# First layer of a fused two-layer kernel: order of TensorE's work in the second half of a step

## The diff under test

TensorE takes three blocks of a step earlier: the last quarter of the scores (tile l2), the router's product (l4) and the output projection (l3) now stand between the transpose of yn and the transposes of q and k (n). The waits of each block go with it. The other engines' programs are the same.

```diff
--- before.py
+++ after.py
@@ -968,6 +968,19 @@
                 if l3.exists:
                     y_normed.wait(pe, l3)
                     nc.tensor.transpose(t_ps[:, 3, :], yn[:, :], eye_sb[:, :]).then_inc(yn_transposed.sem, 1)
+                if l2.exists:
+                    scores(l2, 3)
+                if l4.exists:
+                    xnt_copied.wait(pe, n)
+                    xn1t_copied.wait(pe, l4)
+                    ynt_copied.wait(pe, l3)
+                    nc.tensor.matmul(t_ps[:, 1, 0:8], xn1t[:, l4.batch, :], rw[:, :], start=True, stop=True).then_inc(routed.sem, 1)
+                if l3.exists:
+                    ynt_copied.wait(pe, l3)
+                    rotated.wait(pe, n, 3)
+                    values_placed.wait(pe, n)
+                    gate_in_ready.wait(pe, n)
+                    nc.tensor.matmul(p_ps[:, 0:C], ynt[:, :], wo[:, :], start=True, stop=True).then_inc(out_projected.sem, 1)
                 if n.exists:
                     rotated.wait(pe, n)
                     parts_doubled.wait(pe, n)
@@ -979,19 +992,6 @@
                         last = nc.tensor.transpose(q_ps[:, i, :], xs[:, n.batch, 4 * i:4 * i + 4, :, :].rearrange("p h s d -> p (h s d)"),
                                                    eye16_sb[:, :])
                     last.then_inc(qk_transposed.sem, 1)
-                if l4.exists:
-                    xnt_copied.wait(pe, n)
-                    xn1t_copied.wait(pe, l4)
-                    ynt_copied.wait(pe, l3)
-                    nc.tensor.matmul(t_ps[:, 1, 0:8], xn1t[:, l4.batch, :], rw[:, :], start=True, stop=True).then_inc(routed.sem, 1)
-                if l3.exists:
-                    ynt_copied.wait(pe, l3)
-                    rotated.wait(pe, n, 3)
-                    values_placed.wait(pe, n)
-                    gate_in_ready.wait(pe, n)
-                    nc.tensor.matmul(p_ps[:, 0:C], ynt[:, :], wo[:, :], start=True, stop=True).then_inc(out_projected.sem, 1)
-                if l2.exists:
-                    scores(l2, 3)
                 if l1.exists:
                     maxima_ready.wait(pe, l1)
                     ynt_copied.wait(pe, l3)
```

## The program it belongs to

```python
# layer 0: windowed attention, gated by a ternary linear layer
q, k, v = split(xn @ w_attn.T)            # 16 heads of 8
q, k = rotary(q), rotary(k)
scores = where(0 <= i - j <= 64, q @ k.T / sqrt(8), -1e30)
s = (softmax(scores) @ v) @ w_proj.T
g = silu(xn @ ternary(weight).T * alpha + bias)
x = x + s * g
# layer 1: causal polynomial attention, gated by a mixture of 8 experts (top 2)
xn = layernorm(x)
s = chebyshev_linear_attention(xn)
g = silu(layernorm(top2_experts(xn, logits = xn @ router_w.T + router_b) + xn))
x = x + s * g
```

## The kernel as it stood

| what | before |
|---|---|
| device time, median of 3 (lowest to highest) | 799.55 us (799.36 to 799.61) |
| the profiled execution: its own time, its span | 796.29 us, 794.5 us |
| granted TensorE clock, mean | 0.891 of full |
| busy: PE, PEld, DVE | 603.5, 395.4, 618.7 us (76%, 50%, 78%) |
| busy: ACT, POOL | 450.5, 435.3 us (57%, 55%) |

### Profiler output for the unedited kernel

One profiled execution on the slowest core, in us unless ns is written; L12 is line 12 of the kernel. 1 busy time (PEld: TensorE's weight loads), 2 busy tenths in 40 slices (PEclk: granted clock), 3 DMA queues, 4 the chain that ended last, 5 costly groups with the idle time before them and its releaser, 6 DMA issues.

```text
span 794.5 us, 22188 instructions
## 1 busy us (share of the span) xinstructions
PE 603.5 (76%) x7035; PEld 395.4 (50%) x7097; DVE 618.7 (78%) x1579; ACT 450.5 (57%) x1115; POOL 435.3 (55%) x693
## 2 busy tenths in 40 slices
PE   1788888888887888886134689988888886585770
PEld 0466666666665655564112356655655564242330
DVE  4688888888788778875179799999999999951447
ACT  0565555555454555552022888888988894315443
POOL 3235555555455787773775345444544453777751
PEclk9999999999799999997557999999999999666665
DMA  9999999900000000000022133333333321121212
GB/s 213 363 284 286 288 288 287 282 0 0 1 0 7 17 21 17 17 19 5 33 102 65 41 107 108 107 108 107 107 118 110 109 93 44 50 53 40 54 53 66
DMA packets 126475, 80.84 MB, mean 102 GB/s; under 512 B 10936, under 2 KB 117312, under 8 KB 126400
## 3 DMA queue, kind: packets, MB, share of 16 engines
q1 hardware_dynamic: 121264, 70.89, 29.8%
q0 software_dynamic: 5136, 9.02, 4.3%
HBM read 18.85 MB, written 49.55 MB: 86 GB/s over the span
## 4 chain that ended last, share of the span: by engine, by line
DVE 41%; PE 29%; issue 14%; ACT 7%; POOL 5%; DVEq 1%; DMA 1%; SPq 1%; POOLq 0%; ACTq 0%
DVE yts L1443 4%; DVE kv L1416 4%; DVE kv L1426 3%; DVE mneg L1188 3%; DVE yn L1447 3%; PE q_ps L979 3%; PE e_ps L1110 2%; DVE pr L1441 2%; DVE kv L1417 2%; POOL xbuf L495 2%; PE y_ps L912 2%; DVE rot L1230 2%; PE m_ps L862 1%; PE p_ps L1028 1%; ACT pexp L618 1%
## 5 line engine op out<-in xcount | busy, mean ns | idle before, releaser
L618 ACT ACTIVATE pexp<-e_ps 128x512 f32<-128x512 f32 x128 | 76.5, 597 | 69.9 <-PE e_ps L895 66.6
L1188 DVE TENSOR_REDUCE mneg<-m_ps 128x4 bf16<-128x512 f32 x128 | 84.8, 683 | 17.7 <-PE m_ps L862 17.4
L566 POOL DMA_INDIRECT experts_sb<-ybuf,slots x64 | 63.6, 993 | 30.3 <-issue 18.9
L1072 PE MATMUL m_ps<-xs,wb 128*128 128x512 f16 x276 | 75.0, 381 | 3.1 <-ACT xs L736 3.1
L495 POOL DMA_INDIRECT xbuf<-x,slots x64 | 64.5, 1008 | 16.6 <-issue 15.1
L1035 PE MATMUL y_ps<-kv,tri_sb 128*128 128x432 f32 x64 | 36.2, 652 | 31.9 <-DVE pr L1442 18.8
L912 PE MATMUL y_ps<-pexp,vd 128*32 128x128 f32 x512 | 57.8, 295 | 2.4 <-ACT pexp L618 0.6
L876 PE MATMUL e_ps<-early 128*128 128x256 bf16 x256 | 51.2, 281 | 0.9 <-DVE early L1273 0.6
L560 POOL TENSOR_TENSOR pexp<-rot,pexp 128x512 f16<-128x512 f32 x24 | 28.9, 1204 | 41.9 <-ACT pexp L728 41.9
L503 POOL COPY xn_all<-early 128x128 f32<-128x128 f32 (+1 forms) x32 | 12.8, 401 | 71.1 <-DVE early L1198 71.1
L638 ACT COPY early<-t_ps 128x128 f32<-128x128 f32 x32 | 8.5, 266 | 67.6 <-PE t_ps L954 29.7
(11 more groups left out here) (229 smaller groups left out, 2035.5 us busy)
## 6 DMA issues: line engine op xcount, KB each, us to landing
xbuf<-zero_sb SPq DMA_DIRECT2D x71, 256.0 KB, 4.0
ybuf<-zero_sb SPq DMA_DIRECT2D x71, 256.0 KB, 3.6
wb<-experts_sb SPq DMA_DIRECT2D x46, 256.0 KB, 2.3
xs<-xbuf SPq DMA_DIRECT2D x23, 256.0 KB, 2.7
ybuf<-vd SPq DMA_DIRECT2D x23, 256.0 KB, 2.2
experts_sb<-in_experts_w SPq DMA_DIRECT2D x8, 512.0 KB, 6.8
x_all<-in_x SPq DMA_DIRECT2D x8, 256.0 KB, 5.5
xbuf<-x,slots POOLq DMA_INDIRECT x64, 2.3
```

What stands on the lines that cost most here:

```text
L566: nc.gpsimd.indirect_dma_start(yg[:, n, k, b * C:b * C + C], None, ybuf, bass.IndirectOffsetOnAxis(ap=slots[:, k, B * n + b:B * n + b + 1] ...
L618: nc.scalar.activation(pexp[:, j, :, :], e_ps[j % 2][:, :, :], ACT.Exp, scale=float(D) ** -0.5).then_inc(exp_ready.sem, 1)
L1072: last = nc.tensor.matmul(u_ps[f % 2], wb1[:, i % 2, f, a, :], xg16[:, i % 2, b, :], start=k == 0, stop=k == len(PARTS) - 1)
L1188: nc.vector.tensor_reduce(mneg[:, n.batch, j // 2, (j % 2) * NG:(j % 2) * NG + NG], m_ps[j % 2][:, :, :], AX.X, ALU.max, negate=True).then ...
```

## Expected

Neither engine saturated in the first layer: VectorE and TensorE wait in turn, and the output projection's end counts. Terms of 3 to 4 and 4 to 6 us, some 8 us of 799.55, gave 791.5 us, between 784 and 800.

## Measured

The kernel needs nearly the same time, 0.48% less.

| what | before | after |
|---|---|---|
| device time, median of 19 runs each (lowest to highest) | 799.61 us (794.09 to 803.18) | 795.51 us (790.79 to 799.03) |
| ratio to before, 95% interval | | 0.9952 (0.9931 to 0.9973) |
| profiled execution: its own time, span | 796.29, 794.5 us | 796.02, 794.2 us |
| mean granted TensorE clock of that execution | 0.891 | 0.883 |

The account below looks back on a forecast made before the run.

Parts of the forecast that it names:

- the steps with scatters: First-layer steps where GpSimd issues the scatters: projection about 0.6 us earlier, some ten steps, 4 to 6 us.
- The sum's 24 and ten steps: First layer: about 24 ordinary steps giving 3 to 4 us, some ten with GpSimd's scatters giving 4 to 6 us.
- the last weighting needn't wait: Ordinary step: the fourth exponential follows the copy of ynt, not the scores at 138.12; no size of its own.
- What counts is how early the output projection ends: First layer: VectorE's residual, placing of the maxima and next step's first scores hang on the output projection's end.
- the term of 3 to 4 us: Ordinary steps: output projection at most 0.2 us earlier, probably 0.1 to 0.2, over about 24 steps.
- The later transposes have slack: Ordinary step: q and k transposes start 0.85 us later, harmlessly, since their ScalarE copies are freed early too.
- My way to the other side: First layer: late ynt holds transposes, their copies and next maxima; 0.3 us lost in 32 steps, 809 us; slower 0.14.

## Review

### Why the prediction was right on the side and wrong on the cause

**Direction and size.** I forecast 791.5 us, 8 us less than before: 3 to 4 us from the output projection that ends earlier in the ordinary steps, 4 to 6 us from the same in the steps with scatters. The kernel came to 795.5, faster by 3.8 us. It came out faster by another block of the change than the one that I had costed, and two errors of the sum, a gain that wasn't there and one that wasn't counted, partly cancel: that the side was right is in good part luck. (The sum's 24 and ten steps are also more than the 31 that there are.)

**The main cause of the measured gain** is the last quarter of the scores. Moved alone ahead of the transposes of q and k it took the kernel to 789.99 us (ratio 0.989), and in a second set to 793.07 (0.991), against 0.995 for the whole change. Before, the fourth exponential waited for these scores, the last weighting of the values for the exponential, and the next step's first matmuls for the weighting. In a common count from VectorE's sum of the rotation (L1232) the exponential starts at 3.85 us before and at 2.42 after. With the scores moved but the exponential held back until the third weighting, to 4.23 us, the kernel took 808.29 us: the scores pay by the earlier exponential. That they fill a wait of TensorE pays next to nothing, since with router and projection alone moved, the exponential at 4.30 us and that wait unfilled, a step takes 10.75 instead of 10.66 us. The prediction did see that the last weighting needn't wait, and gave it no term of its own.

**"What counts is how early the output projection ends" was the step that failed.** Router and projection moved alone made the kernel slower, 810.69 us. In an ordinary step I gave the projection 0.1 to 0.2 us, on the estimate that the router, which TensorE does just ahead of it, could follow the end of the copy of its input ynt by some 0.06 us. It follows by 0.14 us (copy ended at 169.45, router 169.59), and before the change it followed by the same 0.14 us (167.97, 168.11), since the transposes ended just as ynt came. Both traces have the residual, VectorE's `x + s * g`, 3.49 us after the rotation's sum began. So the term of 3 to 4 us measures as nothing. An ordinary step did become 0.04 us shorter, half a microsecond in all, but it is as short with the scores alone moved.

**Even an earlier projection would have gained nothing by itself.** With the projection put ahead of the router the residual came 0.13 us earlier, and the kernel took 794.78 us, as without. VectorE's next operation, the sum into x_all, ended 4.34 us after the rotation's sum either way, 0.15 us behind GpSimd's subtraction in its split of the experts' weights. With that split moved one block back as well it took 785.13 us.

**The steps with scatters** were forecast at 4 to 6 us by the freed projection. The projection was indeed freed: counted from the rotation's sum its start went from 3.45 to 2.99 us, and the end of the sum into x_all from 5.20 to 4.33 us, in a typical step of before and of router and projection moved alone. Yet the twelve steps from tile 19 on took 134.4 us before, 134.7 with router and projection alone, 131.0 and 130.3 with the scores alone, in which the projection starts as late as before, and 131.2 and 133.3 in two traces of the whole change. The saving of 1 to 4 us there goes with the scores. It isn't proven by these traces alone: with GpSimd's split moved alone the same steps also took 130.8 us, while the kernel took 798.10, as before.

**"The later transposes have slack"** holds only with the scores ahead of them. Alone, the later transposes push scores, exponential and weighting: the ordinary step went from 10.3 to 10.75 us. My way to the other side was 0.3 us lost in each of 32 steps and 809 us; the run with router and projection alone came to 810.69. The numbers meet partly by chance: I had the transposes hold up their own copies and the next maxima, while the trace shows the scores and the exponential behind them, and the steps lost 0.45 us, or up to 1.8 us where the clock fell. In the full change the two parts meet, and the scores take this loss away.

**What took part of the gain back.** In the two traces of the changed kernel the clock fell to its lower level twice in the ordinary steps, for 3.4 us each time, and made steps of 11.2 to 11.6 out of 10.3, some 2 us in all. The traces of the kernel before and of the scores alone show none there. This fits the gap between the scores alone and the whole change, but the second set of both (793.07 and 793.46 us) leaves that gap open. Why the clock falls in the one order and not the other wasn't found. The place of the projection alone doesn't decide it: the kernel with the projection left behind the transposes and the exponential held back has such a drop too, and the changed order with ynt copied early has none.

### What to carry to other kernels

When a block of work is moved in one engine's queue, follow every chain that passes through the gap, not only the wait with the largest total: here two chains of nearly equal length (10.30 and 10.27 us) closed the step, through the residual and through the fourth exponential, and the one that wasn't costed decided. Moving several blocks at once hides opposite effects (0.989 and 1.018 gave 0.995), so time each alone. A wait that a move exposes can be removed where it arises: the changed order with one ScalarE copy one place earlier and one GpSimd block one place later took 774.37 us, and with the projection ahead of the router as well 771.41 us.

### What the runs showed of the hardware

A VectorE operation that waits for GpSimd shows no idle time, only a longer duration. The sum of two 128x128 operands takes 0.29 us when it starts first, 0.79 us where GpSimd's subtraction and 0.48 us where its cast had just started, and ends 0.14 to 0.15 us after it; It works the other way too: subtractions that started 0.00, 0.08 and 0.13 us behind VectorE's sum lasted 0.83, 0.74 and 0.69 instead of 0.67 us, and each ended 0.53 us after the sum. Who starts first decides, and in the changed kernel with ynt copied early 0.03 us decided over 0.5 us of a step (10.27 against 9.66 to 9.79 us).

The Trainium skill, SBUF — State Buffer, Who interferes with whom, says that a VectorE instruction with two SBUF inputs contends with a GpSimd instruction that reads SBUF, and that the one that issues first holds the shared ports for the whole instruction while the other fully blocks. These traces agree: 0.29 against 0.79 us for the same sum, by which of the two started first, and the one that came second ends a fixed time behind the other, whenever it started.

The clock fell to its lower level (granted 0.50, 1.2 GHz) for 3.4 us in the middle of ordinary steps of the changed kernel. In the 10.3 us ahead of the first drop TensorE was busy for 9.16 us, and its longest wait was 0.76 us, for ynt; ahead of the second its last wait was 0.82 us. In the same 10.3 us of the kernel before it was busy for 9.03 us, with a longest wait of 0.79 us, and no drop followed. What makes the difference stays open.
